# List rows added by the DMA engines, f32 weights and products, and gathers that begin within the adjacency stream

## The edit

- The host passes the adjacency and its transpose as two arrays. A list is now gathered as 8 KB rows of `adj` into one of four buffers (L458 and on of the new kernel, `list_rows`), and the rows of `adj_t` are gathered on top of them with an adding DMA (`list_columns`). ScalarE casts the sum to fp8 and adds up its rows (`cast_list`); the own two lists take their transposed rows by a DMA that casts to fp8.
- W, the scaled x1, the patch and the row picking stay f32: no splits into two f16 parts, and one product in place of three.
- The keys of the pairs are made by integer operations on VectorE, no longer by float ones on GpSimd.
- Three batches of rest lists in place of five; gathers of x and of the first four lists begin while the stream runs; the order on every engine is adapted. Eight gather buffers in place of six.

```diff
-        NG = 6
+        NG = 8
+        NL = 4
-        lbuf = sb("lbuf", [P, 2, 2 * N], F32)
+        lbuf = sb("lbuf", [P, NL, N], F32)
-        w16 = sb("w16", [P, 2, NT, OWN], F16)
+        w_f = sb("w_f", [P, NT, OWN], F32)
-        BATCHES = ((0, 2), (2, 6), (6, 10), (10, 14), (14, 16))
+        BATCHES = ((0, 4), (4, 10), (10, 16))
-        MATCH_BANKS = (0, 1, 4, 5)
+        MATCH_BANKS = (0, 1, 6, 7)
-        LIST_ORDER = (S0, S0 + 1, S1, S1 + 1, 0, 1, RS, RS + 1)
-        SUM_AT = {12: S0, 13: S0 + 1}
+        SUM_AT = {8: 0, 9: 1}
+        X_AT = {4: 0, 5: 1, 8: 2, 9: 3, 10: 4}
+        SCALE_AT = {5: (0, 2), 6: (2, 4), 11: (4, 6), 12: (6, 8), 13: (8, 10)}
+        ROWS_AT = {12: 0, 13: 1, 14: 2, 15: 3}
...
# GpSimd
+            def list_rows(k):
+                if k < NL:
+                    pool.wait_ge(list_clear, k + 1)
                 else:
+                    pool.wait_ge(list_cast, k - NL + 1)
+                pool.wait_ge(found, OT)
+                pool.wait_ge(rest_idx, 1)
+                pool.indirect_dma_start(lbuf[:, k % NL, :], None, adj, ...).then_inc(l_in[k], 16)
+
+            def list_columns(k):
+                pool.wait_ge(l_in[k], 16)
+                pool.indirect_dma_start(lbuf[:, k % NL, :], None, adj_t, ...,
+                                        compute_op=ALU.add).then_inc(l_in[k], 16)
...
-            pair_keys()
-            gather_list(S0)
-            gather_list(S0 + 1)
             pool.wait_ge(cleared, 2)
-            for t in range(6):
+            for t in range(4):
                 gather_x(t)
-            gather_list(S1)
-            gather_list(S1 + 1)
-            for t in range(6, 11):
+            for k in range(NL):
+                list_rows(k)
+            for t in range(4, 7):
                 gather_x(t)
-            gather_list(RS)
-            gather_list(RS + 1)
-            for t in range(11, 14):
+            for k in range(NL):
+                list_columns(k)
+            for t in range(7, 10):
+                gather_x(t)
+            list_rows(NL)
+            list_rows(NL + 1)
+            for t in range(10, 13):
                 gather_x(t)
             pool.wait_ge(pid_set, 1)
             pool.indirect_dma_start(e_pair[:], ...)
+            gather_x(13)
             pool.wait_ge(idx_set, 1)
...
+            list_columns(NL)
+            list_columns(NL + 1)
             gather_x(14)
...
-            split_w(0)
-            gather_x(15)
...
-            split_u(3)
+            for t in range(15, NT + ADD_GAP):
+                gather_x(t)
...
# TensorE
             def own_y(t):
-                for b in range(OT):
-                    for k in range(2):
-                        pe.matmul(bank[:, b, :], w16[:, k, t, blk(b)], uh[:, t, :], ...)
-                pe.wait_ge(u_lo, t + 1)
-                for b in range(OT):
-                    pe.matmul(bank[:, b, :], w16[:, 0, t, blk(b)], ul[:, t, :], ...)
+                for b in range(OT):
+                    last = pe.matmul(bank[:, b, :], w_f[:, t, blk(b)], v32[:, t, :], start=(t == 0), stop=(t == NT - 1))
...
# ScalarE
+            def cast_list(k):
+                act.wait_ge(l_in[k], 32)
+                act.activation(s_list[:, OT + k, :], lbuf[:, k % NL, :], ACT.Copy, accum_out=l_sum[:, OT + k:OT + k + 1],
+                               saturate=False).then_inc(list_cast, 1)
...
             def norm_out(g):
-                        act.activation(uh[:, t, :], v32[:, t, :], ACT.Identity, bias=nb, scale=scl).then_inc(u_hi, 1)
-                        act.activation(v32[:, t, :], v32[:, t, :], ACT.Identity, bias=nb, scale=scl).then_inc(u_f32, 1)
+                        act.activation(v32[:, t, :], v32[:, t, :], ACT.Identity, bias=nb, scale=scl).then_inc(u_set, 1)
...
# VectorE, order
             for q in range(QP):
                 match(q)
-                if q == 5:
-                    list_sum(S1)
-                if q == 9:
-                    list_sum(S1 + 1)
-                if q == 13:
-                    add_rows(0)
-                if q == 17:
-                    add_rows(1)
...
+            edge_max()
+            add_rows(9)
             list_weights()
             row_exp()
```

More of the change, by code:

```diff
@@ L33, with gnn_residual_kernel @@
 ADD_GAP = 3
-def gnn_residual_kernel(nc, x_pad, adj2, diag, pairs, wq_t, wk_t, bq, bk, roll, out):
-    N, D = adj2.shape[0], x_pad.shape[1]
+def gnn_residual_kernel(nc, x_pad, adj, adj_t, diag, pairs, wq_t, wk_t, bq, bk, roll, out):
+    N, D = adj.shape[0], x_pad.shape[1]
     E = pairs.shape[0]
@@ L176, in gnn_residual_kernel @@
         du = flat[:, D:2 * D]
[L177 to L180, removed]
         diag_m = own8[:].rearrange("p a n -> p (a n)").bitcast(F16).rearrange("p (r t k m) -> p r t k m", r=4, t=2, k=2)
[L182 to L190, removed]
+        early = w_f[:].rearrange("p t i -> p (t i)")
+        pair_i = early[:, 0:2 * QN].bitcast(I32)
+        pair_w = early[:, 2 * QN:4 * QN].bitcast(I32).rearrange("p (n c) -> p n c", c=2)
+        pair_r = early[:, 4 * QN:6 * QN].bitcast(I32)
+        lo_i = early[:, 6 * QN:7 * QN].bitcast(I32)
+        hi_128 = early[:, 7 * QN:8 * QN].bitcast(I32)
+        iotas = sgn[:].rearrange("p q n -> p (q n)")[:, 0:4096].bitcast(I32)
+        iota_i = iotas[:, 0:2 * P + 1]
+        hi_i = iotas[:, 300:300 + P]
+        q_i = iotas[:, 450:450 + QP]
         late = key_l[:].rearrange("p q m -> p (q m)").bitcast(F32)
         same_row, other_row = late[:, 0:P], late[:, P:2 * P]
[L193 to L198, removed]
+        own_hot = late[:, 2 * P:4 * P]
+        we = late[:, 4 * P:6 * P]
         spent = a8[:].rearrange("p a n -> p (a n)").bitcast(F32)
@@ L227, in gnn_residual_kernel @@
         expand_rhs = sem("expand_rhs")
-        l_in = [sem(f"l_in{k}") for k in range(RS)]
+        l_in = [sem(f"l_in{k}") for k in range(LG - OT)]
+        own_in = [sem(f"own_in{b}") for b in range(OT)]
         pairs_in = sem("pairs_in")
@@ L248, in gnn_residual_kernel @@
         summed = sem("summed")
+        list_cast = sem("list_cast")
+        list_clear = sem("list_clear")
         c2_set = sem("c2_set")
@@ L378, in load_tile @@
                     sp.wait_ge(found, J - NS + 1)
-                sp.dma_start(stage[:, J % NS, 0:N], adj2[blk(J), 0, :]).then_inc(a_in[J % NS], 16)
+                sp.dma_start(stage[:, J % NS, 0:N], adj[blk(J), :]).then_inc(a_in[J % NS], 16)
             def load_x(c):
                 sp.dma_start(v32[:, 2 * c:2 * c + 2, :], x_tiles[:, 2 * c:2 * c + 2, :]).then_inc(x_in[c], 16)
-            for J in range(OT):
-                load_tile(J)
+            load_tile(0)
             sp.wait_ge(cleared, 1)
             for part in (0, 32):
-                sp.dma_start(pair_i[part:part + QP], pairs.rearrange("(q n) c -> q n c", q=QP)).then_inc(pairs_in, 16)
+                sp.dma_start(pair_i[part:part + QP], pairs.rearrange("(q n) c -> q (n c)", q=QP)).then_inc(pairs_in, 16)
             sp.dma_start(roll_t[:], roll).then_inc(roll_in, 16)
             sp.dma_start(diag_t[:], diag).then_inc(diag_in, 16)
-            for J in range(OT, NS):
+            for J in range(1, NT):
                 load_tile(J)
[L393 to L400, removed]
+                if J in X_AT:
+                    load_x(X_AT[J])
+            for c in range(len(X_AT), NT // 2):
+                load_x(c)
             sp.wait_ge(cast, NT)
@@ L495, in gather_x @@
                     gather_rest(t - ADD_GAP)
[L497 to L531, removed]
-            pool.memset(pair_i[0:64], 0.0).then_inc(cleared, 1)
+            pool.memset(pair_i[0:64], 0).then_inc(cleared, 1)
             pool.iota(iota_i[:, 0:2 * P], [[1, 2 * P]], base=1, channel_multiplier=0).then_inc(iota_set, 1)
@@ L604, in low_rows @@
                 if q == 0:
-                    pe.wait_ge(keys_set, 1)
-                    pe.wait_ge(keys_l, 7)
+                    pe.wait_ge(keys_set, 3)
+                    pe.wait_ge(keys_l, 6)
                 if q >= 2:
@@ L670, in own_y @@
             def own_y(t):
-                pe.wait_ge(w_lo, t // 2 + 1)
-                pe.wait_ge(u_hi, t + 1)
+                pe.wait_ge(w_saved, t // 2 + 1)
+                pe.wait_ge(u_set, t + 1)
                 for b in range(OT):
-                    for k in range(2):
-                        pe.matmul(bank[:, b, :], w16[:, k, t, blk(b)], uh[:, t, :], start=(t == 0 and k == 0), stop=False)
-                pe.wait_ge(u_lo, t + 1)
-                for b in range(OT):
-                    pe.matmul(bank[:, b, :], w16[:, 0, t, blk(b)], ul[:, t, :], start=False, stop=False)
+                    last = pe.matmul(bank[:, b, :], w_f[:, t, blk(b)], v32[:, t, :], start=(t == 0), stop=(t == NT - 1))
+                    if t == NT - 1:
+                        last.then_inc(y_mm, 1)
             def live_rows():
@@ L719, in _ @@
                         rest_lists(n)
+                if J in ROWS_AT:
+                    row_sums(ROWS_AT[J])
```

(169 more changed lines are left out.)

171 lines of the change are left out of this document (60 added, 111 removed).

## What the kernel has to compute

```python
def _L0_gnn_ref(inst_feature, aggregator_matrix, rel_pair_index, Wq, bq, Wk, bk):
    N, H, E, HEADS = (1500, 512, 10000, 8)
    ...
    q = (inst_feature[sub] @ Wq.T + bq).reshape(-1, HEADS, DK)
    k = (inst_feature[obj] @ Wk.T + bk).reshape(-1, HEADS, DK)
    att = ((q * k).sum(-1) / np.sqrt(DK)).T.astype(inst_feature.dtype)
    scores = scores.at[:, sub, obj].set(att)
    scores = jnp.where(mask[None], -jnp.inf, scores)
    scores = scores.at[:, di, di].set(1e-07)
    attn = jax.nn.softmax(scores, axis=2)
    return attn.sum(axis=0) / HEADS @ inst_feature
...
x = _layernorm(x + L0(x, adj, pairs, Wq, bq, Wk, bk))
# L1: S = (adj + adj.T) * 0.5 + I, scaled by deg ** -0.5 on both sides
x = _layernorm(x + (1e-08 * ones) ... )   # called with Coefficient2 = adj, A = adj
#   y = adj @ (dinv * S * dinv) @ x
```

## The kernel as it stood

| | |
|---|---|
| time, median of 3 | 285.38 us (284.42 to 290.15) |
| span of the profiled execution, slowest core | 283.1 us |
| spans of the 8 cores | 275.8 to 283.1 us |
| PE, busy | 131.0 us (46%) |
| DVE, busy | 175.6 us (62%) |
| ACT, busy | 117.1 us (41%) |
| POOL, busy | 139.8 us (49%) |
| DMA from HBM | 52.07 MB read |
| chain that ended last | DVE 26%, DMA 26%, PE 20%, ACT 13%, POOL 7%, issue 5% |

### One profiled run, no edit

How to read it: one execution, slowest core, us unless ns; L and a number is a source line. 1 busy time by engine, 2 the same in 40 slices (tenths; PEclk the granted TensorE clock), 3 DMA queues, 4 the chain that set the end, 5 groups by cost and what they waited for, 6 DMA issues and landing times.

```text
span 283.1 us, 3077 instructions; the slowest of 8 cores (275.8 to 283.1 us)
## 1 busy us (share of the span) xinstructions
PE 131.0 (46%) x1010; PEld 73.3 (26%) x1010; DVE 175.6 (62%) x470; ACT 117.1 (41%) x182; POOL 139.8 (49%) x108
## 2 busy tenths in 40 slices
PE   0112213223434348366710141949876902999940
PEld 0111001002213123111300111925563702544410
DVE  3499997238469865798970699502955870385250
ACT  1699605438877960000015002940363063027711
POOL 5799920002236878868885460350563686006320
PEclk9999999999999999675555555779998985899995
DMA  7999689999999699996887150330122200000002
GB/s 184 289 314 267 234 265 319 328 330 345 328 325 341 148 234 318 272 217 124 230 245 137 45 94 16 76 56 0 23 45 35 49 2 0 0 0 2 0 5 80
DMA packets 13875, 44.75 MB, mean 158 GB/s; under 512 B 3621, under 2 KB 3621, under 8 KB 11017
## 3 DMA queue, kind: packets, MB, share of 16 engines
q1 hardware_dynamic: 6748, 26.39, 28.2%
q0 software_dynamic: 7104, 18.09, 27.5%
HBM read 52.07 MB, written 0.52 MB: 186 GB/s over the span
## 4 chain that ended last, share of the span: by engine, by line
DVE 26%; DMA 26%; PE 20%; ACT 13%; POOL 7%; issue 5%; SPq 0%; POOLq 0%; ACTq 0%; DVEq 0%
DMA stage<-in_adj 17%; DMA lbuf<-in_adj,nbr_u 6%; DVE nbr_u L1083 5%; PE bank L640 4%; PE bank L703 3%; PE bank L675 3%; POOL lbuf L531 3%; DVE s_list L1139 2%; ACT a L883 2%; DMA e_pair<-in_pairs,e_pid 2%; ACT v L940 2%; POOL v L467 2%; PE bank L771 2%; PE bank L678 2%; DVE w L1221 2%
## 5 line engine op out<-in xcount | busy, mean ns | idle before, releaser
L467 POOL DMA_INDIRECT v<-in_x,nbr_u x32 | 54.1, 1690 | 53.0 <-issue 36.1
L1083 DVE FIND_INDEX8 nbr_u<-eights,stage 128x8 uint32<-128x2056 f32 x16 | 36.7, 2294 | 0.0
L531 POOL TENSOR_TENSOR lbuf<-v,own_t 128x512 f16<-128x512 f32 x16 | 18.4, 1157 | 25.1 <-ACT v L934 25.1
L883 ACT ACTIVATE a<-stage 128x2048 fp8e4<-128x2048 f32 x14 | 26.8, 1911 | 8.2 <-DMA stage<-in_adj 8.2
L486 POOL DMA_INDIRECT gbuf<-in_x,rest_i x16 | 16.7, 1041 | 26.9 <-PE bank L640 23.5
L640 PE MATMUL bank<-gbuf,spread 128*128 128x512 f32 x32 | 22.1, 784 | 1.6 <-DVE v L1183 1.6
L599 PE MATMUL bank<-ones_h,a 128*128 128x1 f16 x224 | 8.1, 166 | 29.0 <-ACT a L883 29.0
L658 PE MATMUL bank<-r_list,s_list 128*128 128x128 f16 x256 | 21.5, 239 | 0.0
L1082 DVE TENSOR_TENSOR stage<-stage,off_diag 128x128 f32<-128x128 f32 x16 | 5.2, 324 | 25.9 <-ACT a L883 19.7
L918 ACT ACTIVATE rows<-rows 128x4 f32<-128x4 f32 x4 | 0.8, 206 | 49.0 <-DVE rows L1227 49.0
L888 ACT ACTIVATE sgn<-bank,half_p 128x500 fp8e4<-128x500 f32 x20 | 12.5, 674 | 19.3 <-PE bank L609 19.3
(11 more groups left out here) (318 smaller groups left out, 352.6 us busy)
## 6 DMA issues: line engine op xcount, KB each, us to landing
stage<-in_adj SPq DMA_DIRECT2D x16, 1024.0 KB, 14.6
v<-in_x SPq DMA_DIRECT2D x8, 512.0 KB, 20.2
own_t<-in_adj SPq DMA_DIRECT2D x2, 1024.0 KB, 21.9
stage<-in_wq_t SPq DMA_DIRECT2D x1, 1024.0 KB, 7.8
stage<-in_wk_t SPq DMA_DIRECT2D x1, 1024.0 KB, 21.8
v<-in_x,nbr_u POOLq DMA_INDIRECT x32, 9.3
out_dram<-x_own SPq DMA_DIRECT2D x2, 256.0 KB, 2.7
gbuf<-in_x,rest_i POOLq DMA_INDIRECT x16, 6.5
```

What stands on the lines that cost most here:

```text
L467: pool.indirect_dma_start(v32[:, t, :], None, x_pad, bass.IndirectOffsetOnAxis(ap=u32(nbr_u[:, t, s:s + 1]), axis=0), bounds_check=N - 1, ...
L531: pool.tensor_tensor(ul[:, t, :], v32[:, t, :], uh[:, t, :], ALU.subtract).then_inc(u_lo, 1)
L883: act.activation(dst, stage[:, J % NS, 0:N], ACT.Copy, accum_out=row_sum[:, J:J + 1], saturate=False).then_inc(cast, 1)
L1083: dve.max_index(nbr_u[:, J, :], eights[:, 0, :], stage[:, J % NS, :]).then_inc(found, 1)
```

## A guess before measuring

Transfers bound the kernel up to about 160 us, then a chain of small steps and TensorE. 285.4 - 10 (fetch) - 4.5 - 4 (edge chain) - 10 + 10 (tail) = 267, plus 3 for weights: 270 us, range 254 to 287.

## Measured

The kernel now needs 2.8% more time.

| | before | after |
|---|---|---|
| time, median | 284.9 us (4 runs) | 292.27 us (4 runs, 290.13 to 292.75) |
| ratio to before, 95% interval | | 1.0285 (1.0218 to 1.0352): slower |
| span of the profiled execution | 283.1 us, core 6 | 290.6 us, core 3 |

What follows compares the result with a forecast made beforehand.

Steps and rivals of the forecast that it cites:

- The stream ends 24 us later: DMA stream: some 8 MB of list rows and x gathers move into it; at 329 GB/s it ends near 118 us, not 94.
- The matches take about 17 us without the list wait and end near 135 us: Match stage: without the 17.81 us list wait it ends where it ends now, so this move alone wins nothing.
- The pair fetch starts 10 us sooner, as fewer x gathers stand ahead of it: GpSimd, behind the matches: the fetch, at 152.05 us because x gathers are still worked off, starts some 10 us sooner.
- VectorE's list sums and one ScalarE pass leave the edge chain, 8.5 us: Edge chain: last list sums leave VectorE, about 4.5 us; one ScalarE pass fewer per normalised tile, about 4 us.
- The tail comes out even: 10 us of splits gone, 10 us of f32 products more: Tail: GpSimd splits save about 10 us; f32 y costs 7 us more over 16 tiles, row picking and patch about 3.
- The weights for W's products come after the edge maximum, 3 us: The weights start only after the edge maximum, which adds 3 us to the forecast time.
- The strongest way to the other side: Adding gathers of 8 KB rows hold back adjacency tiles; stream ends near 135 us, kernel 294; slower by over 2%: 0.14.

## Afterwards

### Why the prediction was wrong

It said 270 us, 15 us faster; the kernel took 292.27 us against 284.9 us, 2.85% slower.

**Main cause of the measured outcome.** The changed order puts the gathers of the last two of its six gathered lists on GpSimd ahead of the fetch of the live pairs. These gathers need buffers that ScalarE's first list casts free; those casts stand in ScalarE's queue behind the square roots of the first norm group, and those need variances that VectorE makes only after all matches. GpSimd sat idle for 26.06 us, and the pair fetch left 30.3 us after the start of the last match (mean of the 8 cores; 19.5 us before the change). With nothing changed but the place of those two gathers, behind the fetch, the kernel took 273.91 us, ratio 0.9654 (0.9627 to 0.9681): the loss turned into a gain of 3.5%. With the casts moved ahead of the square roots instead, it took 279.87 us, ratio 0.9818 (0.9744 to 0.9893). So the same wait, lifted from either side, explains more than the whole loss. TensorE's granted clock doesn't explain it: in the changed kernel core 4 had 1.00, the level of 2.4 GHz, from 85 to 160 us, sent its fetch only at 156.6 us and took 285.9 us, against a mean of 286.4 us of the eight cores.

Step by step:

- *The stream ends 24 us later.* Mis-sized: the last index search starts 6.9 us later (101.8 against 94.9 us, means). The prediction counted 8 MB of further transfers. But before, two lists of 2 MB had been gathered inside the stream as well; after, four times 1 MB are (issued from 58.4 to 63.9 us), and the adding gathers are issued from 93.4 us on, when it is nearly over. Of the traffic only x gathers came in anew. Most of the 6.9 us come not from a longer stream but from a wait on VectorE: the 14th of the 16 searches starts only 2.3 us later (85.7 against 83.4 us, means), the 15th 7.5 us later (97.1 against 89.6 us). Between them VectorE sat idle for 5.4 to 9.2 us on every core, for an addition of gathered x rows that the change had put ahead of the 15th search; the gather that it waits for took 12.78 us to land on the slowest core. No run moved this addition, so what it costs in the end is not shown.
- *The matches take about 17 us without the list wait and end near 135 us.* The mechanism was right: 14.3 us from the first to the last start on the slowest core in place of 27.6 us. They ended at 129.7 us in place of 134.3 us, as the stream was less late than forecast.
- *The pair fetch starts 10 us sooner, as fewer x gathers stand ahead of it.* **This step failed.** It left at 159.21 us, not near 142 us: 7.2 us later than before, although the matches had ended 4.6 us sooner. The prediction looked at which gathers stand ahead of the fetch, and not at what these wait for: it put the wait for the casts at nothing, and it was 26.06 us.
- *VectorE's list sums and one ScalarE pass leave the edge chain, 8.5 us.* The mechanism was right and the size somewhat too large: from the first use of the fetched pairs to the edge projections it took 23.5 us (162.45 to 185.98) in place of 29.5 us (158.12 to 187.59), so 6 us less. Counted from the fetch's issue it is 26.8 in place of 35.5 us, which comes near 8.5 us only because the fetch itself landed in 3.23 us in place of 6.04 us.
- *The tail comes out even: 10 us of splits gone, 10 us of f32 products more.* Too low a gain. With the f32 part alone the kernel took 279.89 us, ratio 0.9784 (0.9688 to 0.988). The f32 products cost 8.3 us behind the start of the row picking, but the picking started 11.9 us earlier, because the splits had stood between ScalarE's last save and it. The changed kernel has this gain too: there the picking starts about 1 us after the last product for W does, against 12.4 us before. It is hidden in the total, as that last product starts 13.1 us later (234.0 against 220.9 us; all means). One f32 product of 128x512 takes 0.86 us and an f16 one 0.215 us, 4.0 to 1. The Trainium skill, FP8 and Floating Point Precision, TensorE Precision Notes, has "True FP32: 4 passes through PE array"; the trace agrees, 0.86 against 4 x 0.215 us.
- *The weights for W's products come after the edge maximum, 3 us.* Near: with the casts moved ahead the ratio was 0.9818, and with some of the products for W drawn ahead of the softmax as well it was 0.9622 (273.52 us). About 4 us of that come with the order, the rest with other differences between the executions.
- *The strongest way to the other side* was put at 294 us, near the measured time, but by another cause: adding gathers that hold back the stream to 135 us. The last index search ended at 105.8 us, and the adding gathers of list rows were issued too late to hold it back, so that mechanism did not act.

The loss also hid a gain. As the f32 part alone gives a ratio of 0.9784 and the whole change 1.0285, the moved lists, gathers and keys cost, if the two simply multiply, some 5%; with the wait lifted the whole stands at 0.9654, so by the same estimate the moved part is then worth a gain of 1.3%, uncertain by about 1%, as the interval of the f32 run is that wide to either side. How much of that is owed to the lists, to the keys or to the gather order was not tried. The keys, now made by VectorE, delay its first index search by 12.1 us (21.9 against 9.8 us, means), a lag that was down to 2.3 us at the 14th.

### What to carry to other kernels

When work is moved on an in-order engine, follow the wait of every item that now stands ahead of the critical one, through all engines, to its root: here two gathers that nobody needed soon stood ahead of a small fetch that a long chain needed, and their root lay two engines away, behind ScalarE's queue on VectorE, behind the very stage that the change had shortened. Place an item that waits for a buffer behind the urgent ones, or free the buffer at the first idle moment of the engine that drains it. And price a "slower" product together with the helper work it removes: one f32 product of 0.86 us in place of three f16 ones of 0.215 us was a net gain here, because the helper stood between two stages.

### What the runs showed that was not expected

- Plain gathers of 8 KB list rows and adding gathers of x rows did not slow the stream: together with the adjacency tiles the DMA engines moved 323 GB/s from 40 to 85 us, against 329 GB/s before. The adding gathers of list rows ran later. From 85 to 106 us, the stretch in which they were issued, the DMA engines were as busy (1.06 against 1.02) but moved 266 GB/s; adding gathers of x rows and the last tiles ran beside them, so which of these moves less in the same time stays open. An adding gather kept GpSimd for 1.55 us, a plain one of list rows for 0.99 us.
- The granted clock fell earlier in the changed kernel, but not on all cores. From 85 to 106 us it was 1.00 on all eight cores before; after, it was 0.50, 0.58 and 0.63 on three and 1.00 on five, the slowest core (0.58) going down to 0.50, the level of 1.2 GHz, from 106 to 130 us. With the last lists' rows behind the fetch it was 0.50 to 0.57 on five cores, though that kernel took 18 us less, and 1.00 on the core that had 0.58; that core's 20 matches took 12.6 us from first to last start in place of 14.3 us. From 40 to 85 us TensorE had been busy 18.57 us of the 45 there and 18.13 us in the changed kernel. Why the clock falls on one core and not on another stays open; in the match stage the difference is 1.7 us.
- A fetch of one small row per partition was used 3.3 us after its issue in the changed kernel, where the queue had stalled before it, 4.0 us in the kernel before, and 4.8 us and 9.2 us in the two kernels in which the wait was lifted from GpSimd's or from ScalarE's side (means of the cores). With the casts moved ahead, 5.9 us of the 18.4 us by which the fetch left earlier were lost again in this way; which transfers held it up was not tested.
